# A four-layer graph network on one core: all engine programs written out block by block, tables read in place, and two slot scatters per block moved to a later stage

## Chip, core and metric

One core of a Trainium2 chip runs one program. The metric is the device time of one execution in microseconds. Three runs of the kernel before gave 6082.35, 6094.1 and 6105.55 us; the median is 6094.1 us.

## What is computed

The input is a node table x of 100000 x 128 float32, 25000 edges (src, dst, sorted by dst) and two edge attributes. Four layers follow; each normalises its rows, clips them at zero, sends messages along the edges and adds the result to x:

```python
h = jnp.maximum(_layernorm(x, axis=-1), 0.0)
x = x + _L0_gnn_ref(h, edge_attr_128, edge_index, ...)   # gated sums by target, then a batch norm over all nodes
h = jnp.maximum(_layernorm(x, axis=-1), 0.0)
x = x + _L1_gnn_ref(h, edge_index, edge_attr_2, ...)     # attention, four heads, softmax by target
h = jnp.maximum(_layernorm(x, axis=-1), 0.0)
x = x + _L2_gnn_ref(h, L2_gnn_W, edge_index)             # means by target and by source
h = jnp.maximum(_layernorm(x, axis=-1), 0.0)
x = x + _L3_gnn_ref(h, edge_index, ...)                  # means by target
```

Most nodes have no edge. They go through all layers as plain blocks of 1000 rows ("ticks"); the rows that edges touch are kept apart in slots and put into the output at the end.

## The kernel before

A block is 1000 edges or rows: J = 8 columns of P = 125 partitions. The 25000 edges make 25 blocks (EIT), the nodes 100. The program is a row of stages, each with programs of its own for the five engines, semaphores between them and a barrier behind each:

- **c**: constants, tables of columns (src_i, dst_i, once_i, slot_v, lead_i and so on, [125, 200], one column for each 125 edges).
- **A**: for each edge block the rows of sources and targets are gathered from x (xu, xv), gates, sums over runs of equal targets (class Runs), and the sums for the batch norm over four plain blocks (gram).
- **N, W**: batch norm coefficients; three ticks that fill a pipe.
- **B, C, D**: layers 0 to 2 of the edge rows, with plain blocks through all four layers beside them. B scatters slot numbers (name_sources, then name_leads); C gathers slot numbers and projected rows for the attention; D gathers rows forward and adds sums backward into memory (add_back).
- **E, F**: the last layer of the edge rows, with scatters into the output.

**Order of the work.** Each engine works in its own fixed order. `pipeline` (L400 to L422) takes a list of steps and a place for each, a number of blocks: the integer part says how many turns back the block lies, the fraction sorts the steps within a turn. The first and last turns are written out; the turns between are a hardware loop (`eng.Fori`, L418) whose block number is a register. So semaphore thresholds and table columns come from register arithmetic, and an operand that takes no register (an index column of a gather, a stationary matrix, a scalar column) is first copied from its table into a small tile: src8, once8, slot8, dst8 (L945 to L961), s8, l8, scale4 and shift4 (L1054, L1091, L1111, L1112), the run tables on and ends (`take_rows`, L797 to L800), red8 (L1587), sd8, pu8, slot_s, src8 in C (L1508 to L1524), from8 and idx8 in D (L1784, L1799), lead8 and slot8 in B (L1334 to L1347), put8 (E), from8 and lead8 in F (L2117, L2124). Normalisation factors of the plain blocks are kept in stage A and copied back by VectorE for the ticks (`coef`, L497, L498).

**GpSimd** issues every gather (`gather`, L719) and scatter (`scatter`, L724), one instruction per column of 125 rows. In A a turn is `fetch_sources` (8 gathers) and `fetch_targets` (8 gathers), with a slot scatter behind the columns 2, 5 and 7 of each (NAME_AFTER), six a block (NAMED = 6). The scatters all write the table slot_of, and later ones must win, so each waits until the one before it has landed (`name_slot`, L946 on). The other two columns of a block (J - NAMED) are scattered in B by `name_sources`, again one after the other; then `name_leads` scatters 8 columns a block, which don't depend on each other, but its copy waits for the landing of the block before (L1346). In C a turn is take_slots, source_rows, find_slots, target_rows, 24 gathers; source_rows waits until VectorE has used the rows before (`values`, L1633 to L1640). In D a turn is 8 gathers (`sources`) and four `add_back` steps of two accumulating scatters; each step waits for the landing of the step before (L1803). In F a turn is 8 gathers of the next block and 8 scatters of this one.

**VectorE, ScalarE, TensorE** do statistics (L469 to L478), normalise (L522), transpose (L540) and multiply (L572), and the runs: `carry` (L817), `sums` (L849). The **SP queue** issues all plain loads and stores, each behind a wait of its own.

Of the kernel before, what the change touches and what calls it, by code (L numbers as in the profile page):

```python
# [25 lines left out]
i32 = mybir.dt.int32  # L26
# [88 lines left out]
def gnn_program(nc, x, src_pt, dst_pt, run_last, run_last_before, run_end_before, dst_next_pt, src_row, dst_row, dst_prev_row,  # L115
# [284 lines left out]
    def pipeline(eng, period, steps, count=EIT, tail=0, places=None):  # L400
# [15 lines left out]
        end = max(last, count + first - tail)  # L416
        if end > last:
            with eng.Fori(last, end) as i:  # L418
                for back, _, _, what in steps:
                    what(eng, i - back if back else i)  # L420
        for n in range(end, count + last):
            peeled(n)  # L422

    class Stage:


        def __init__(self, ctx, tag, units, when=None, period=None, gram_bank=None, banks=4):
# [28 lines left out]
            self.s_scales_kept = s("scales_kept") if any(u.kept for u in units) else None  # L456
# [29 lines left out]
        def factors(self, k):  # L486

            return self.u[k].kept or (self.sm[k % NST][:, 5, :], self.off[k % NST][:, :])

        def coef(self, v, i, k):  # L490
            sm, n, u = self.sm[k % NST], self.plan.n, self.u[k]
            if u.known:
                b, back = self.plan.user(k, NST)
                v.wait_ge(self.s_norm, i * (2 * n) + (2 * b + 2 - back * 2 * n + START))
                u.ready(v, i)
                scale, shift = u.known(i)
# [4 lines left out]
            scale, shift = self.factors(k)  # L501
            v.wait_ge(self.s_std, i * full + (before + 1 + START))
            if u.kept:
                v.wait_ge(self.s_scales_kept, START + i)
# [6 lines left out]
        def norm(self, a, i, k):  # L511
            pl, h = self.plan, self.h[k % NH]
            b, back = pl.user(k, NH)
            a.wait_ge(self.s_coef, START + i * pl.n + k + 1)
# [5 lines left out]
            scale, shift = self.factors(k)  # L520
# [63 lines left out]
        def vector(self, ends={}, at={}):  # L584
            steps = []
            for k, w in enumerate(self.when):
                steps.append((*at.get(("coef", k), (w + 1, 0)), lambda v, i, k=k: self.coef(v, i, k)))
                if self.u[k].known is None:
                    steps.append((*at.get(("stats", k), (w, 1)), lambda v, i, k=k: self.stats(v, i, k)))
# [31 lines left out]
    class Tick:  # L621
# [4 lines left out]
        def __init__(self, x0, final, s_x0, s_stored, first, every=1, tag=""):  # L626
# [10 lines left out]
            def norms(i):  # L637
                g = self.block(i) * J if isinstance(i, int) else i * (self.every * J) + self.first * J
                return scale0[:, bass.ds(g, J)], shift0[:, bass.ds(g, J)]
# [46 lines left out]
        def load(self, sp, i):  # L686
# [4 lines left out]
            at = self.block(i) * B if isinstance(i, int) else i * (self.every * B) + self.first * B  # L691
# [39 lines left out]
    def to_rows(c8):  # L731

        return c8[:, :].unsqueeze(2).to_broadcast([P, J, P])
# [26 lines left out]
    NAMED = 6  # L760

    class Runs:
# [5 lines left out]
        def __init__(self, ctx, tag, V, width, s_row, carry_bank, banks, drow=None, stored=None, rows=P + 1):  # L768
# [8 lines left out]
            self.S, self.ends = t("S", [rows, J, P]), t("ends", [P, J * R])  # L777
            self.on, self.kept, self.total = t("on", [R, R]), t("kept", [R, width]), t("total", [P, J, width])
            if drow is not None:
                self.d8 = t("d8", [P + 1, J], i32)  # L780
            self.s_eq, self.s_step = s("equalities_ready"), s("step")
            self.s_carry, self.s_kept, self.s_sum, self.s_total = s("carry_in_psum"), s("carry_kept"), s("sum_in_psum"), s("sum_kept")
            self.s_tail = s("carry_moved")
            self.ch = Chain(self.s_step, 1)
# [12 lines left out]
        def take_rows(self, v, i):  # L797
            v.wait_ge(self.s_carry, START + i)
            DV.tensor_copy(self.on[:, :], goes_on[:, bass.ds(i * R, R)])
            DV.tensor_copy(self.ends[:, :], run_ends[:, bass.ds(i * (J * R), J * R)]).then_inc(self.s_eq, 1)  # L800

        def equalities(self, v, i):
            step = self.ch.start(v, i)
            v.wait_ge(self.s_sum, START + i * self.n)
            v.wait_ge(self.stored, START + i * 32)
            step(DV.tensor_copy(self.d8[:, :], dst_f[:, bass.ds(i * J, J)]))
            v.wait_ge(self.s_row, START + i * 16 + 16)
            DV.tensor_tensor(self.S[0:P + 1], by_tile(self.drow),
                             self.d8[:, :].unsqueeze(2).to_broadcast([P + 1, J, P]), ALU.is_equal)
            self.take_rows(v, i)  # L810

        def carry(self, pe, i):
            pe.wait_ge(self.s_eq, START + i + 1)
            pe.wait_ge(self.s_kept, START + i)
            out_ = self.carry_bank[0:R, :]
            for j in range(J):
                PE_.matmul(out_, self.ends[:, j * R:(j + 1) * R], self.V[0:P, j, :], start=j == 0, stop=False)  # L817
            PE_.matmul(out_, self.on[:, :], self.kept[:, :], start=False, stop=True).then_inc(self.s_carry, 1)  # L818
# [18 lines left out]
        def sums(self, *gs):  # L837
            def do(pe, i):
                if gs[0] == 0:
                    self.moved(pe, i + 1)  # L840
                    if self.drow is None:
                        pe.wait_ge(self.s_row, START + i * 32 + 32)
                for g in gs:
# [26 lines left out]
    with ExitStack() as ctx:  # L870
# [11 lines left out]
        scale4, shift4 = tile("scale4", [P, 4 * J]), tile("shift4", [P, 4 * J])  # L882
        grams = [Unit(f"g{n}", xg[n], gram=True, ready=lambda v, i, n=n: v.wait_ge(s_xg[n], START + i * 32 + 32),
                       kept=(scale4[:, n * J:(n + 1) * J], shift4[:, n * J:(n + 1) * J]))
# [18 lines left out]
        s8, l8 = tile("s8", [P, J], i32), tile("l8", [P, J])  # L903
        later = tile("later", [P, J])
        src8, dst8 = tile("src8", [P, J], i32), tile("dst8", [P, J], i32)
        once8, slot8 = tile("once8", [P, NAMED], i32), tile("slot8", [P, NAMED], i32)
# [3 lines left out]
        counting = Chain(sem_of(ctx, "A_counting_step"), 2)  # L910
# [1313 lines left out]
```

## Time and profile before

| what | value |
|---|---|
| median of three runs | 6094.1 us |
| profiled execution, own time | 6086.83 us |
| its span, first to last instruction | 6085.1 us |
| mean granted TensorE clock | 0.812 of 2.4 GHz |
| busy share PE, PEld, DVE, ACT, POOL | 68, 56, 67, 62, 57% |
| memory read and written | 450.88 and 371.83 MB, 135 GB/s |
| instructions | 110402 |

No engine is busy for more than 68% of the span, and the stages have different limits, so the table has to be read stage by stage. PE is the matrix unit, PEld its weight loads, DVE VectorE, ACT ScalarE, POOL GpSimd. Register, branch and semaphore instructions count as idle.

### The profile page before, as it was taken

The page shows a single profiled execution, that of the slowest core. Times are in us where ns is not written, and L with a number is a line of the kernel's source. Part 1 is how long each engine was busy: PE and PEld are TensorE (multiplying, and loading weights), DVE is VectorE, ACT ScalarE, POOL GpSimd, SP SyncE. Part 2 cuts the span into 40 slices and gives each one's busy share as a digit, 9 for nine tenths or more (in the row PEclk, how much of TensorE's full clock was granted, in tenths as well). Part 3 has the DMA queues.
Part 4 walks back from the last instruction along what each step waited for, and adds up shares of the span by engine and source line. Part 5 has one row for each costly group of instructions (what it writes and reads, how often), then busy time and mean ns, then how long its engine had stood idle before and what let it go on. Part 6 is the DMA issues. An engine that isn't in the chain of part 4 may idle for free. (4 is left out here: it accounts for less than half of the span.)

```text
span 6085.1 us, 110402 instructions
## 1 busy us (share of the span) xinstructions
PE 4141.0 (68%) x25979; PEld 3412.8 (56%) x25979; DVE 4078.8 (67%) x13043; ACT 3758.5 (62%) x9031; POOL 3441.1 (57%) x2855
## 2 busy tenths in 40 slices
PE   2666676668888884777777758888888577732232
PEld 2555555557777773666666657666666466621221
DVE  5777777757777774888888867777777577720111
ACT  2767676658888884666666658888887555510000
POOL 4666666512454303777777725665665354557777
PEclk9888888879999897777777779999999777755555
DMA  3666666516667653334334435556555599832222
GB/s 101 183 187 180 186 184 182 159 48 172 155 156 172 157 157 110 96 107 115 107 107 108 109 100 125 126 115 128 125 118 114 124 237 238 231 93 72 76 73 65
DMA packets 710212, 821.72 MB, mean 135 GB/s; under 512 B 215116, under 2 KB 551209, under 8 KB 710148
## 3 DMA queue, kind: packets, MB, share of 16 engines
q1 hardware_dynamic: 478706, 707.58, 42.1%
q0 software_dynamic: 230944, 113.34, 10.9%
q8 instruction: 19, 0.31, 0.0%
q14 instruction: 45, 0.37, 0.0%
q10 hardware_dynamic: 498, 0.11, 0.0%
HBM read 450.88 MB, written 371.83 MB: 135 GB/s over the span
## 5 line engine op out<-in xcount | busy, mean ns | idle before, releaser
L1805 POOL DMA_INDIRECT back_sums<-D_bs,D_idx x200 | 409.1, 2045 | 348.0 <-DMA back_sums<-D_bs,D_idx 260.5
L522 ACT ACTIVATE D_h<-xl,D_off,D_sm 125x128 f32<-125x128 f32 x1200 | 477.0, 484 | 6.9 <-DVE D_off L507 6.9
L724 POOL DMA_INDIRECT slot_of<-B_slot,B_lead x250 | 319.0, 1276 | 217.2 <-issue 112.2
L2148 DVE TENSOR_SCALAR F_rc<-F_run_total 125x8 f32<-125x8 f32 x25 | 4.3, 171 | 601.2 <-ACT F_run_total L858 601.2
L817 PE MATMUL F_carry<-F_pu,F_run_ends 125*9 125x129 f32 x400 | 89.1, 416 | 431.2 <-DMA F_pu<-proj,F_from 431.2
L724 POOL DMA_INDIRECT out<-E_x4S,E_put x200 | 258.9, 1294 | 204.6 <-issue 196.7
L534 PE MATMUL A_gram<-A_h 125*128 125x129 f32 x1600 | 258.3, 324 | 160.0 <-ACT A_h L522 160.0
L719 POOL DMA_INDIRECT C_pv<-proj,C_sd x200 | 303.2, 1516 | 76.4 <-issue 76.4
L719 POOL DMA_INDIRECT C_ss<-slot_of,C_src x200 | 300.8, 1504 | 76.2 <-issue 53.3
L534 PEld LDWEIGHTS A_gram<-A_h 125*128 125x128 f32 x1600 | 238.3, 232 | 185.5 <-ACT A_h L522 172.7
L719 POOL DMA_INDIRECT D_fu<-fwd,D_from x200 | 270.8, 1354 | 112.2 <-issue 84.0
L823 ACT ACTIVATE F_run_kept<-F_carry 9x129 f32<-9x129 f32 x25 | 6.7, 269 | 525.9 <-PE F_carry L818 525.9
L522 ACT ACTIVATE A_h<-A_xg,A_shift,A_scale 125x128 f32<-125x128 f32 x800 | 318.0, 481 | 21.3 <-DVE A_shift L507 21.2
L719 POOL DMA_INDIRECT C_pu<-proj,C_pu x200 | 255.7, 1278 | 130.2 <-DVE C_run_kept L1640 74.8
L719 POOL DMA_INDIRECT A_xv<-x,A_dst x200 | 273.2, 1366 | 84.6 <-issue 82.7
L817 PEld LDWEIGHTS F_carry<-F_pu,F_run_ends 125*9 125x9 f32 x400 | 51.3, 133 | 464.4 <-issue 438.1
L182 POOL DMA_DIRECT2D scratch<-slot_v x14 | 8.0, 574 | 530.6 <-POOLq L192 506.8
L719 POOL DMA_INDIRECT A_xu<-x,A_src x200 | 255.7, 1278 | 85.4 <-issue 85.1
L719 POOL DMA_INDIRECT F_pu<-proj,F_from x200 | 258.5, 1292 | 77.8 <-issue 53.3
L724 POOL DMA_INDIRECT out<-F_outb,F_lead x200 | 239.8, 1199 | 82.9 <-issue 82.9
L724 POOL DMA_INDIRECT slot_of<-A_slot,A_once x150 | 191.5, 1276 | 164.3 <-DMA slot_of<-A_slot,A_once 125.8
L540 PE MATMUL B_tp<-ident,B_h 125*128 125x125 f32 x1400 | 196.0, 281 | 110.3 <-ACT B_hT L554 86.6
(476 smaller groups left out, 14793.1 us busy)
## 6 DMA issues: line engine op xcount, KB each, us to landing
A_xg<-x SPq DMA_DIRECT2D x100, 448.0 KB
back_sums<-A_zero SPq DMA_DIRECT2D x50, 451.5 KB
D_x<-x SPq DMA_DIRECT2D x50, 448.0 KB
out<-D_final SPq DMA_DIRECT2D x50, 448.0 KB
A_drow<-dst_row SPq DMA_DIRECT2D x25, 492.2 KB
A_srow<-src_row SPq DMA_DIRECT2D x25, 488.3 KB
D_srow<-src_row SPq DMA_DIRECT2D x25, 488.3 KB
E_backD<-back_sums SPq DMA_DIRECT2D x25, 451.5 KB
```

Of the source, the lines that this page charges most:

```text
L182: pool.dma_start(scratch[0:1, :], slot_v[0:1, 0:1]).then_inc(sem, 16)
L522: ins = AC.activation(h[:, j, 0:C], self.u[k].x[:, j, :], ACT.Relu, scale=scale[:, j:j + 1], bias=shift[:, j:j + 1])
L534: ins = PE_.matmul(self.gram_bank[:, 0:CW], h[:, j, 0:C], h[:, j, :], start=False, stop=False)
L540: ins = PE_.transpose(self.tp[half][:, j * P:(j + 1) * P], h[:, half * HALF + j, 0:C], ident[0:P, 0:P])
L719: return GP.indirect_dma_start(out=to, out_offset=None, in_=table, in_offset=bass.IndirectOffsetOnAxis(ap=index, axis=0))
L724: return GP.indirect_dma_start(out=table, out_offset=bass.IndirectOffsetOnAxis(ap=index, axis=0), in_=of, in_offset=None, bounds_check=lim ...
L817: PE_.matmul(out_, self.ends[:, j * R:(j + 1) * R], self.V[0:P, j, :], start=j == 0, stop=False)
L823: AC.activation(self.kept[:, :], self.carry_bank[0:R, :], ACT.Copy).then_inc(self.s_kept, 1)
L1805: GP.indirect_dma_start(out=back[:, :], in_=bs[:, n, :], in_offset=None, compute_op=ALU.add, out_offset=bass.IndirectOffsetOnAxis(ap=idx8[ ...
L2148: step(DV.tensor_scalar(rc8[:, :], runs.total[:, :, C], 1.0, None, ALU.max))
```

## The change

1. `pipeline` has no loop: every turn of every engine is written out, so block numbers, thresholds and addresses are constants. (The parameter tail, which D used, is gone.)
2. Columns are read from the tables where they lie; the small tiles, their copies and the waits that guarded the tiles go, on VectorE and GpSimd. Stage A writes the normalisation factors straight into scale0 and shift0; `norm` (ScalarE) reads them there and itself waits for the tick's load. In C slots are gathered straight into slot_s.
3. NAMED = 4, NAME_AFTER = (3, 7): four slot scatters a block in A, four in B.
4. New places (orders) on all engines of A, C and D; W, B: the same order with the removed steps taken out. C's and D's GpSimd orders in a turn become source_rows, target_rows, find_slots and add 3, add 0, add 1, add 2, sources 0 to 3 (before: add 2, sources 0 to 2, add 3, sources 3, add 0, add 1).

```diff
-    def pipeline(eng, period, steps, count=EIT, tail=0, places=None):
+    def pipeline(eng, period, steps, count=EIT, places=None):
...
-        end = max(last, count + first - tail)
-        if end > last:
-            with eng.Fori(last, end) as i:
-                for back, _, _, what in steps:
-                    what(eng, i - back if back else i)
-        for n in range(end, count + last):
+        for n in range(last, count + last):
             peeled(n)
...
-            if u.known:
...
-                DV.tensor_copy(sm[:, 5, :], scale)
-                DV.tensor_copy(self.off[k % NST][:, :], shift).then_inc(self.s_coef, 1)
-                return
...
-            a.wait_ge(self.s_coef, START + i * pl.n + k + 1)
+            if self.u[k].known:
+                self.u[k].ready(a, i)
+            else:
+                a.wait_ge(self.s_coef, START + i * pl.full(pl.n) + pl.full(k) + 1)
...
-    NAMED = 6
+    NAMED = 4
+    NAME_AFTER = (3, 7)
+
+    def column(t, i, j):
+
+        return t[:, i * J + j:i * J + j + 1]
...
             def fetch_sources(pool, i):
 
-                pool.wait_ge(s_u, FIRST + i * (16 * J))
-                GP.tensor_copy(src8[:, :], src_i[:, bass.ds(i * J, J)]).then_inc(s_cols, 1)
                 pool.wait_ge(s_once, START + i + 1)
-                pool.wait_ge(s_map, FIRST + i * (16 * NAMED))
-                GP.tensor_copy(once8[:, :], once_i[:, bass.ds(i * J, NAMED)]).then_inc(s_cols, 1)
-                GP.tensor_copy(slot8[:, :], slot_v[:, bass.ds(i * J, NAMED)]).then_inc(s_cols, 1)
-                wait_sw(pool, s_cols, START + i * 3 + 3)
...
                 for j in range(J):
-                    gather(xu[:, j, :], x[:, :], src8[:, j:j + 1]).then_inc(s_u, 16)
+                    gather(xu[:, j, :], x[:, :], column(src_i, i, j)).then_inc(s_u, 16)
...
             pipeline(pool, 1, [fetch_sources, fetch_targets],
-                     places=(0.25, 0.75))
+                     places=(0.75, 1.25))
...
-                     places=(1.93, 1.83, 2.26, 2.21, 2.17, 2.36, 2.31, 2.6, 2.55, 2.4, 2.69, 2.45, 2.79, 2.5,
-                             2.12, 0.74, 2.02, 2.64, 2.88, 2.98, 3.07))
+                     places=(3.08, 2.92, 3.38, 3.27, 3.17, 3.52, 3.33, 3.83, 3.58, 3.42, 3.62, 3.48, 3.98,
+                             3.73, 3.23, 0.78, 3.12, 3.88, 4.03, 4.67))
...
             def name_leads(pool, i):
 
-                pool.wait_ge(s_lmap, FIRST + i * (16 * J))
-                GP.tensor_copy(lead8[:, :], lead_i[:, bass.ds(i * J, J)]).then_inc(s_lcols, 1)
-                GP.tensor_copy(slot8[:, :], slot_e[:, bass.ds(i * J, J)]).then_inc(s_lcols, 1)
-                wait_sw(pool, s_lcols, START + i * 2 + 2)
                 for j in range(J):
-                    scatter(slot_of[:, :], lead8[:, j:j + 1], slot8[:, j:j + 1], N - 1).then_inc(s_lmap, 16)
+                    scatter(slot_of[:, :], column(lead_i, i, j), column(slot_e, i, j), N - 1).then_inc(s_lmap, 16)
...
-            pipeline(pool, 1, [target_rows, take_slots, find_slots, source_rows],
-                     places=(0.88, 1.12, 0.62, 1.38))
-            pool.wait_ge(s_cols, START + 2 * EIT)
+            pipeline(pool, 1, [target_rows, find_slots, source_rows],
+                     places=(1.5, 0.83, 2.17))
...
             pipeline(pool, 4, [(p, 0, sources(p)) for p in range(4)] + [(4 + m, 1, add_back(m)) for m in range(J // 2)],
-                     places=(0.19, 0.31, 0.44, 0.69, 1.81, 1.94, 2.06, 2.56))
+                     places=(0.56, 0.69, 0.81, 0.94, 2.19, 2.31, 2.44, 3.06))
...
             def fetch(pool, i):
-                runs.used(pool, i)
-                pool.wait_ge(s_pu, FIRST + i * (16 * J))
-                GP.tensor_copy(from8[:, :], slot_s[:, bass.ds(i * J, J)]).then_inc(s_from, 1)
-                wait_sw(pool, s_from, START + i + 1)
+                if i > 0:
+                    wait_sw(pool, runs.s_sum, START + i * runs.n)
                 for j in range(J):
-                    gather(pu[:, j, 0:C], proj3[:, :], from8[:, j:j + 1]).then_inc(s_pu, 16)
+                    gather(pu[:, j, 0:C], proj3[:, :], column(slot_s, i, j)).then_inc(s_pu, 16)
```

## Rows read from the trace of the kernel before

**Rows 1.** Stages A, B, C, D, E: length, busy per engine (instructions), clock, DMA share, GB/s.

```profile
53.45:1211.00 1157.55, 755.27 (x4454) 609.90 (x4454) 872.12 (x3159) 780.62 (x1851) 741.15 (x655) 0.86 0.64 178
...
1308.00:2358.00 1050.00, 876.07 (x6050) 742.01 (x6050) 790.56 (x2625) 881.45 (x2150) 342.74 (x352) 0.92 0.62 159
2358.00:3613.00 1255.00, 882.86 (x5250) 757.32 (x5250) 975.86 (x2604) 787.83 (x1750) 882.55 (x703) 0.74 0.38 103
3613.00:4816.00 1203.00, 968.40 (x6950) 783.78 (x6950) 887.92 (x3210) 941.53 (x2400) 698.12 (x455) 0.93 0.56 118
4816.00:5382.00 566.00, 401.42 (x2100) 331.05 (x2100) 396.27 (x1052) 273.49 (x650) 264.26 (x226) 0.76 0.85 220
```

**Rows 2.** One block in A, C, D and F, the same columns (PE, PEld, DVE, ACT, POOL).

```profile
602.79:647.44 44.65, 28.68 (x164) 22.45 (x163) 34.87 (x128) 30.77 (x73) 29.42 (x26) 0.85 0.68 184
3004.84:3052.20 47.36, 35.74 (x208) 30.64 (x207) 39.07 (x104) 31.46 (x70) 35.48 (x28) 0.75 0.40 109
4200.88:4245.18 44.30, 39.17 (x282) 31.61 (x282) 35.39 (x128) 37.92 (x98) 26.86 (x19) 0.96 0.59 128
5688.20:5715.39 27.19, 7.93 (x34) 5.66 (x34) 3.13 (x7) 1.64 (x4) 20.36 (x19) 0.50 0.28 75
```

**Rows 3.** Timeline of POOL in stage A: start, us, instruction, [idle before it <-what ended it].

```profile
614.87 1.38 POOL L724 DMA_INDIRECT slot_of<-A_slot,A_once  x1 [1.38 <-DMA slot_of<-A_slot,A_once]
...
621.30 1.23 POOL L724 DMA_INDIRECT slot_of<-A_slot,A_once  x1 [1.87 <-DMA slot_of<-A_slot,A_once]
...
645.82 0.22 POOL L948 COPY A_once<-once_i 125x6 int32 x1 [1.29 <-DMA slot_of<-A_slot,A_once]
```

**Rows 4.** POOL groups, 300 to 900 us of A: count | busy us, mean ns | idle before.

```profile
L719 POOL DMA_INDIRECT A_xv<-x,A_dst x108 | 147.9, 1370 | 46.1 <-issue 44.6 <-DMA slot_of<-A_slot,A_once 1.5
L719 POOL DMA_INDIRECT A_xu<-x,A_src x108 | 138.8, 1285 | 45.6 <-issue 45.3 <-DMA slot_of<-A_slot,A_once 0.3
L724 POOL DMA_INDIRECT slot_of<-A_slot,A_once x81 | 103.6, 1279 | 88.7 <-DMA slot_of<-A_slot,A_once 72.1 <-issue 16.6
```

**Rows 5.** DVE groups, the same stretch and columns: a gather's user, a copy.

```profile
L469 DVE BATCH_NORM_STATS2 A_st<-A_xv 125x6 f32<-125x128 f32 x104 | 21.4, 279 | 40.8 <-DMA A_xv<-x,A_dst 40.8
...
L1111 DVE COPY scale<-A_scale 125x32 f32 x13 | 2.1, 163 | 0.0
```

**Rows 6.** The slot scatters of stage B: first and last start, then two timeline rows.

```profile
L724 POOL DMA_INDIRECT slot_of<-B_slot,B_lead x250: 1184/1190/2228, 1322.4 to 2073.0; - x125
...
1568.35 1.21 POOL L724 DMA_INDIRECT slot_of<-B_slot,B_lead  x1 [0.97 <-POOL B_slot L1347]
...
1586.15 1.03 POOL L1346 COPY B_lead<-lead_i 125x8 int32 x1 [6.14 <-DMA slot_of<-B_slot,B_lead]
```

**Rows 7.** POOL gather groups, 2600 to 3400 us of C, columns as in rows 4.

```profile
L719 POOL DMA_INDIRECT C_pv<-proj,C_sd x136 | 208.1, 1530 | 52.0 <-issue 52.0
...
L719 POOL DMA_INDIRECT C_pu<-proj,C_pu x136 | 175.3, 1289 | 95.3 <-DVE C_run_kept L1640 59.0 <-issue 36.3
```

**Rows 8.** Timeline of POOL in stage D, columns as in rows 3.

```profile
4211.85 1.98 POOL L1805 DMA_INDIRECT back_sums<-D_bs,D_idx  x1 [6.71 <-DMA back_sums<-D_bs,D_idx]
...
4215.33 0.97 POOL L1784 COPY D_from<-slot_s 125x8 int32 x1
...
4245.17 1.98 POOL L1805 DMA_INDIRECT back_sums<-D_bs,D_idx  x1 [3.72 <-DMA back_sums<-D_bs,D_idx]
```

**Rows 9.** Timeline of POOL in stage F, columns as in rows 3.

```profile
5702.18 1.24 POOL L724 DMA_INDIRECT out<-F_outb,F_lead  x1 [1.13 <-issue]
...
5715.38 1.81 POOL L719 DMA_INDIRECT F_pu<-proj,F_from  x1 [0.97 <-POOL F_from L2117]
```

**Rows 10.** The queues that bring instructions (packets, MB), and the loops' branches on PE.

```profile
q8 instruction: 19, 0.31, 0.0%
q14 instruction: 45, 0.37, 0.0%
...
L418 PEldq COMPARE_BRANCH  x147: 76/208/229, 167.1 to 6061.7; - x147
```

More of the change, by code:

```diff
@@ L637, in norms @@
             def norms(i):
-                g = self.block(i) * J if isinstance(i, int) else i * (self.every * J) + self.first * J
-                return scale0[:, bass.ds(g, J)], shift0[:, bass.ds(g, J)]
+                g = self.block(i) * J
+                return scale0[:, g:g + J], shift0[:, g:g + J]
             def loaded(v, i):
@@ L690, in load @@
             wait_sp(sp, s.s_xh, i * s.plan.adders + (s.plan.added(self.k[0]) - s.plan.adders + START))
-            at = self.block(i) * B if isinstance(i, int) else i * (self.every * B) + self.first * B
+            at = self.block(i) * B
             split_load(sp, self.x0, x[bass.ds(at, B), :].rearrange("(p j) c -> p j c", j=J), self.s_x0)
@@ L1089, in do @@
                     v.wait_ge(s_crd, START + i)
[L1090 to L1091 removed]
                     step(DV.reciprocal(a_, halves(runs.total, half)[:, :, 0:C]))
                     for j in range(half * HALF, half * HALF + HALF):
[L1094 removed]
+                        ins = DV.scalar_tensor_tensor(out=agg[:, j, :], in0=runs.total[:, j, C:2 * C], scalar=column(leads, i, j),
                                                       in1=agg[:, j, :], op0=ALU.mult, op1=ALU.mult)
@@ L1662, in _ @@
                      + [self_logits, logits, maxima, exponents,
-                        values, runs.take_rows, finish],
-                     places=(0.93, 0.78, 1.43, 1.12, 0.97, 1.52, 1.18, 1.02, 1.62, 1.23, 1.73, 1.48, 1.38,
-                             0.07, 0.33, 0.57, 0.68, 0.88, 0.82, 1.27))
+                        values, finish],
+                     places=(1.25, 1.14, 1.81, 1.36, 1.19, 1.92, 1.53, 1.42, 2.03, 2.31, 1.86, 1.69, 0.08,
+                             0.47, 0.64, 0.75, 0.97, 1.58))
         @block.scalar
@@ L1770, in gnn_program @@
         pl = st.plan
-        ch = {n: Chain(sem("step_" + n), c) for n, c in (("source", 3), ("finish", 3), ("mask", 1))}
+        ch = {n: Chain(sem("step_" + n), c) for n, c in (("source", 2), ("finish", 3))}
         start_semaphores()
@@ L1898, in _ @@
             pipeline(v, st.period, st.vector({**ticks[0].ends(), **ticks[1].ends()})
-                     + [runs.take_rows, same_source, finish, mask], tail=3,
-                     places=(1.4, 1.33, 1.67, 1.52, 1.44, 1.71, 1.63, 1.56, 1.87, 1.79, 1.98, 1.9, 1.83, 2.1,
-                             2.02, 1.94, 2.25, 2.17, 2.06, 2.37, 2.29, 2.48, 0.75, 1.6, 2.21, 1.13))
+                     + [same_source, finish, mask],
+                     places=(0.98, 0.89, 1.28, 1.11, 1.02, 1.37, 1.24, 1.15, 1.46, 1.59, 1.5, 1.41, 1.72, 1.63,
+                             1.54, 1.85, 1.76, 1.67, 1.93, 2.07, 1.33, 1.8, 1.2))
         @block.scalar
@@ L1947, in targets @@
                 pe.wait_ge(s_lr, START + i * 16 + 16)
+                pe.wait_ge(runs.s_kept, START + i + 1)
                 pe.wait_ge(s_Bs, START + i * len(GROUPS))
@@ L2154, in finish @@
                 DV.tensor_tensor(outb[:, :, :], meanb[:, :, :], x4d[:, :, :], ALU.add).then_inc(s_res, 1)
-            pipeline(v, 1, [(0, 0, runs.take_rows), (0, 1, finish)])
+            pipeline(v, 1, [(0, 0, finish)])
         @block.scalar
```

229 lines of the change are left out of this document (82 added, 147 removed).

## The prediction

> **What bounds the kernel now.** The busy shares of the whole span name no engine, so I cut the span into stages first. [Rows 1] show how far the limits differ: in A, DVE is busy for 872 of 1158 us, in B ScalarE for 881 of 1050, in C DVE for 976 of 1255, in D PE for 968 of 1203, and E keeps the DMA engines busy for 0.85 of its time. Then I took one block out of the steady part of A, C, D and F [rows 2]: 44.65, 47.36, 44.30 and 27.19 us. What ends a block was read from GpSimd's timeline and from the waits.
>
> *Stage A* is GpSimd's chain, although POOL is busy for only 29.4 of 44.65 us. Between two slot scatters lie two or three gathers, and a scatter lands later than they take: 614.87 to 621.30 is 6.43 us, 1.87 of it waiting; the copy of once_i waits 1.29 us more for the last landing [rows 3]. In 13.5 blocks the landings cost 72.1 us [rows 4], 5.3 a block. DVE then waits for the gathers (40.8 us for xv alone [rows 5]), so it follows.
>
> *Stage C* is a loop between GpSimd and DVE: the source gathers wait until DVE has used the rows before, 59.0 us in 17 blocks [rows 7]. *Stage D* is GpSimd again: pairs of accumulating scatters, each pair waiting for the pair before to land, 3.72 and 6.71 us here [rows 8]. *Stage F* alternates eight gathers and eight scatters, with the gathers' landing and TensorE's sums in the loop. *Stage B* is matrix work with everything of GpSimd beside it.
>
> **The change, part by part.** The sum is made against the profiled execution, 6086.8 us (span 6085.1 and 1.7 around it); the median of the runs lies 7.3 us higher. There are 25 blocks in a stage.
>
> *Register arithmetic and branches.* A turn of the loop costs PE's sequencer 208 ns [rows 10], and it runs while queued matmuls execute. Every engine has work queued when its loop turns. I take 0; the cover is the queue, and without it 147 turns of 208 ns would give 31 us, once. The Trainium skill (Runtime: NRT & Kernel Launch, Instruction fetch mechanics) says that a taken branch to code outside the fetched window stalls for a fetch, and full unrolling is preferred for that. The trace doesn't agree for these loops: the instruction queues moved 64 packets in the whole run [rows 10]. By the rule the gain would be far larger (last rival); the sum goes by the row.
>
> *Stage A, GpSimd.* Two scatters and three to four copies leave each block. With the idle time that their groups show beside landings [rows 4], 8 xv gathers cost 8 x (1.370 + 0.41), 8 xu gathers 8 x (1.285 + 0.42) and four scatters 4 x (1.279 + 0.20): 14.3 + 13.6 + 5.9 = 33.8 us. Four gathers now lie between two scatters, some 6.9 us beside the scatter's own 1.3, more than the 6.43 of [rows 3]: few landings are waited for. So GpSimd no longer sets 44.65.
>
> *Stage A, DVE.* Seven copies of about 0.163 us [rows 5] go: 34.87 [rows 2] becomes 33.7. Now DVE is the fullest, with GpSimd as full, ScalarE at 30.8, and DMA engines at 0.68 x 44.65 = 30.4. No stage keeps its fullest engine busy all the time: B has ScalarE at 0.84 [rows 1], D's block PE at 39.17 / 44.30 = 0.88 [rows 2]. In between, 0.86, gives 33.7 / 0.86 = 39.2 us a block and 25 x 5.45 = **136 us** less. Ends: 33.8 (GpSimd never waits; 271 us less) and 44.65 (0). I choose near the middle because the single row buffers xu and xv still need gathers, landing, statistics and the sum x + h in a row.
>
> *Stage B.* 50 more scatters, each waiting for the one before. 50 took from 1322.4 to 1568.35 [rows 6], 4.92 us each, so 100 take 492. The 200 lead scatters took until 2073.0, 505 us; without the copies and their waits (6.14 us in [rows 6]) they take less. At worst 1322 + 492 + 505 = 2319, before the stage's end at 2358: hidden by the matrix work, and if B were 39 us shorter they would show. Two copies of 0.16 us leave DVE, and it stops waiting for a tick's load at that place: **8 us**, between 0 and 20.
>
> *Stage C.* 16 gathers of slots and targets at 1.530 + 0.382 and 8 of sources at 1.289 + 0.267 [rows 7] make 30.6 + 12.4 = 43.0 us; the copies (four of 0.2 us) and the 3.5 us wait are the rest of 47.36. In the new order DVE takes the logits before the finish of the block before, so the loop through the single buffer pu shortens by that finish. DVE's 39.07 lose five copies (0.9): 38.2 / 0.88 = 43.4. Both ways agree; with one restart left I take 43.7, 25 x 3.66 = **92 us**; ends 43.0 (109) and 47.36 (0).
>
> *Stage D.* The new GpSimd order puts three pairs after a pair (add 3, 0, 1, 2), where before only two followed directly and a source step lay between 3 and 0. A pair with its wait is 4.26 + 3.72 = 7.98 to 4.26 + 6.71 = 10.97 us [rows 8]; three of these, the last pair (4.6) and 8 gathers of 1.66 (13.3) make 41.8 to 50.8, the middle 46.3. The block of [rows 2] has 44.30, the stage's mean is 1203 / 25 = 48.1 with its ends in it. The copies go, among them one of 0.97 us. I take **10 us**; ends 60 less and 100 more. ScalarE's back sums wait for these scatters too; it has 37.92 of 44.30, so some room.
>
> *Stage E.* The copy, its wait for the landing and the dispatch behind it leave the scatter loop, but the DMA engines stand at 0.85 [rows 1]: **10 us**, 0 to 30. *Stage F.* Before the gathers go a copy and a dispatch of 0.97 us, before the scatters 1.13 us [rows 9]. The second saving is lost: the scatters end just when TensorE's sums do, and the gathers wait for those sums. Of the first a dispatch remains: 0.45 us a block, **11 us**, 5 to 30.
>
> *Ends of the stages.* The steps reach up to 1.2 turns further in A (places to 4.89, from 3.68): at most 47 us of filling and draining if places were times; waits decide, I take **10 us more**. Loads and stores on SP are the same in number; only their order changes.
>
> Sum: 136 + 8 + 92 + 10 + 10 + 11 - 10 = 257 us; 6086.8 - 257 = 5830, and 7 more against the median: **5840 us**.
>
> **The rivals.** About 0.5% (30 us) is what a measurement of this kernel can tell from no change.
>
> *Half of it.* The waits come back as waits for ScalarE's normalisation and for gathers that land later once DMA is denser: A at 42.5 (54 us less), C at 45.9 (37 less), the rest 0: 6003. For it: DVE's waits are spread over several partners already. Against: with GpSimd's chain gone, 44.65 has no cause left.
>
> *All of it.* A at 36, C at 43.0, D at its short end, E and F at theirs: 216 + 109 + 60 + 30 + 30 = 445, 5650.
>
> *Slower: instructions are fetched too late.* The trace shows 64 instruction packets for programs that hold each stage's block some 4 to 5 times (first turns, loop, last turns). Written out 25 times they need about 64 x 25 / 4.5 = 355, 291 more. If an engine stood still for each as long as GpSimd for a serial scatter (4.92 us, the nearest row of a full round trip), and a quarter fell on the engine that binds, 73 x 4.92 = 358 us come on top: 5840 + 358 = 6198. It decides from 257 / 73 = 3.5 us a packet on. Against it: first and last turns are written out already, and DVE's idle time there has a partner named. The same page of the Trainium skill says that the fetch of straight code runs ahead of the engine; no run here shows yet how far that holds for whole stages.
>
> *No difference.* DVE's order or the DMA engines hold A and C where they are and D loses what E and F gain: 6094.
>
> *A fetch at each loop turn, now gone* (that page's rule): if 147 turns had each held the binding engine for 4.92 us, 723 us more would go: 5117. No row shows these fetches.
>
> **How the numbers follow.** Forecast 0.62, half 0.21, all 0.05, slower 0.07, no difference 0.04, the page's rule 0.01. Faster by over 0.5%: 0.62 + 0.21 + 0.05 + 0.01 = 0.89; within: 0.04; slower: 0.07. The forecast's own range, from the ends of A and C together, is 5740 to 5930. The range reaches up to 6005 to take in the half case, and down to 5720 for part of the full one.
>
> **What would show it.** Right: POOL's waits for slot_of landings in A fall from 5.3 to under 1.5 us a block; A's block is 38 to 41 us, C's 43 to 45, D's within 2 us of now, F's 26.5 to 27; B's slot scatters end before B's matrix work; the instruction queues have some 300 to 450 packets and no engine waits for them. Wrong: unexplained idle time on DVE or PE at regular distances, D's block above 49, B ending with GpSimd, or A's block staying above 42.

## The result, and the profile after

The changed kernel took 6021.5 us in the median of four runs (6006.64 to 6056.8) beside 6097.05 for the kernel before: a ratio of 0.9887, interval 0.9839 to 0.9934. The interval stays below 1, so it is faster, by 1.1%, where 5840 was forecast with a range that ended at 6005. The profiled execution took 6006.6 us (span 6004.9), 80 less than that of before; 257 less had been worked out. In the changed kernel a gather stands at L706 and a scatter at L711.

First the stages A, B, C, D, E and F of the changed kernel, the columns as in [rows 1]:

```profile
53.57:1093.10 1039.53, 766.75 (x4454) 626.53 (x4454) 841.70 (x2984) 776.33 (x1850) 622.77 (x505) 0.85 0.74 199
1184.40:2222.50 1038.10, 860.42 (x6050) 728.53 (x6050) 776.54 (x2576) 879.25 (x2150) 392.72 (x302) 0.93 0.64 162
2222.50:3457.50 1235.00, 890.21 (x5250) 728.48 (x5250) 949.72 (x2479) 776.98 (x1750) 844.40 (x603) 0.77 0.41 106
3457.50:4763.65 1306.15, 1001.64 (x6950) 808.05 (x6950) 869.21 (x3010) 929.66 (x2400) 681.51 (x405) 0.89 0.47 110
4763.65:5344.50 580.85, 416.36 (x2100) 341.63 (x2100) 393.41 (x1052) 273.67 (x650) 292.30 (x201) 0.71 0.84 215
5344.50:6004.90 660.40, 184.09 (x850) 131.35 (x850) 72.24 (x102) 41.07 (x100) 504.06 (x402) 0.56 0.30 76
```

All runs below are cut in the same way, each stage from its first instruction to the next one's. For the kernel before that gives, from A to F, 1158, 1055, 1255, 1203, 564 and 701 us. So A, C and F gave 118, 20 and 40 us, B 17, N and W together 5, and **D took 103 more**, E 17 more. Every engine is busy for no longer in D than before, apart from TensorE (33 us more, its weight loads 24; the mean granted clock there is 0.89, before 0.93), and the share of the DMA engines fell from 0.56 to 0.47: D does the same work and waits more. TensorE's 33 us are not the reason: in run e9 below it is busy for 1005 us too, in a D of 1220.

One steady block of A, C, D and F, beside [rows 2]:

```profile
616.42:656.82 40.40, 31.16 (x180) 25.87 (x179) 33.51 (x120) 31.07 (x76) 24.58 (x21) 0.84 0.76 204
2948.71:2994.27 45.56, 37.15 (x211) 30.18 (x210) 37.84 (x100) 31.16 (x70) 34.34 (x25) 0.76 0.44 115
4016.44:4068.21 51.77, 40.36 (x281) 32.12 (x281) 35.22 (x124) 37.71 (x99) 27.14 (x17) 0.90 0.48 111
5628.20:5653.94 25.74, 6.82 (x34) 4.54 (x34) 3.02 (x5) 1.64 (x4) 20.87 (x16) 0.62 0.31 79
```

Stage A's GpSimd groups answer to [rows 4]:

```profile
L706 POOL DMA_INDIRECT A_xu<-x,src_i x122 | 151.9, 1245 | 97.2 <-DVE A_a0S L1041 64.6 <-issue 31.4 <-DMA slot_of<-slot_v,once_i 0.6
L706 POOL DMA_INDIRECT A_xv<-x,dst_i x120 | 145.9, 1216 | 108.8 <-issue 108.5 <-DMA slot_of<-slot_v,once_i 0.3
L711 POOL DMA_INDIRECT slot_of<-slot_v,once_i x61 | 76.4, 1253 | 21.6 <-issue 17.3 <-ACT A_h L509 3.4 <-DMA slot_of<-slot_v,once_i 1.0
```

Over these three rows the landings of slot scatters cost 1.9 us in 15 blocks, where they cost 73.9 in 13.5 before [rows 4]. What GpSimd waits for now is VectorE's use of the rows before (64.6 us): GpSimd follows VectorE.

In stage D, GpSimd's timeline shows the new order. One pair of adding scatters waits 11.22 us for the pair before, the next eight gathers run without a pause, then come pairs that wait for 3.90 and 11.05 us:

```profile
4011.87 1.99 POOL L1737 DMA_INDIRECT back_sums<-D_bs,D_idx  x1 [11.22 <-DMA back_sums<-D_bs,D_idx]
...
4016.44 1.26 POOL L706 DMA_INDIRECT D_fu<-fwd,slot_s  x1 [0.30 <-issue]
...
4030.10 2.01 POOL L1737 DMA_INDIRECT back_sums<-D_bs,D_idx  x1 [0.30 <-issue]
...
4038.33 1.99 POOL L1737 DMA_INDIRECT back_sums<-D_bs,D_idx  x1 [3.90 <-DMA back_sums<-D_bs,D_idx]
...
4053.65 1.99 POOL L1737 DMA_INDIRECT back_sums<-D_bs,D_idx  x1 [11.05 <-DMA back_sums<-D_bs,D_idx]
```

The DMA view says when the queues are full. Its first line is the busy share of the DMA engines, in tenths, for 40 slices of the window, the second what they moved. First the changed kernel from 3998 to 4045 us, then the kernel before from 4198 to 4246:

```profile
DMA  9966999895100043441122111111033430002899
GB/s 278 155 144 157 175 312 193 260 338 227 59 0 0 0 27 31 29 76 21 41 69 46 24 41 39 28 44 29 27 8 39 24 37 6 0 4 10 141 291 233
```

```profile
DMA  4000268889899977411296759999663200143400
GB/s 41 12 0 0 13 128 250 179 163 189 306 247 223 270 262 80 46 19 40 54 266 214 148 204 278 231 266 149 135 112 71 54 0 0 3 35 23 46 8 0
```

After, the bulk loads run from 3998 to 4010 and again from 4042, just while GpSimd waits bare (with nothing of its own to issue) for the landing of pairs, and only 21 to 76 GB/s move beside its eight gathers (4016 to 4029). Before, the loads ran from 4203 to 4233, beside one waiting pair (6.71 us) and then beside the gathers (4217 to 4227), and the next pairs landed in quiet (3.72 us) [rows 8].

The whole of D shows the same. Each wait for the pair before was set beside the share of the DMA engines that plain loads and stores (queue q1) took since that pair's second scatter. Under a tenth, the wait is 3.7 to 4.1 us in all 27 cases after, 3.7 to 4.0 in 27 before. Over half, it is 5.4 to 11.4 us, 8.0 in the mean, in 46 cases after, and 7.0 in the mean in 20 before. So 26 more landings fall beside loads; ten waits are over 10 us, none before.

The instruction queues brought 484 packets, a little more than the 300 to 450 forecast:

```profile
q8 instruction: 214, 3.51, 0.3%
q14 instruction: 270, 2.21, 0.1%
```

### The profile page after: what moved, and what is told of

Its sections match the earlier page's. It is cut to its first block and busy times, and to the rows that moved or that the text cites. A ratio compares the mean times of both kernels' runs of the same rounds, so it can differ in the third digit from the quotient of the medians.

```text
span 6004.9 us, 89299 instructions
## 1 busy us (share of the span) xinstructions
PE 4181.5 (70%) x25979; PEld 3413.2 (57%) x25979; DVE 3982.6 (66%) x12437; ACT 3729.3 (62%) x9030; POOL 3340.4 (56%) x2430
## 5 line engine op out<-in xcount | busy, mean ns | idle before, releaser
L711 POOL DMA_INDIRECT slot_of<-slot_v,once_i x200 | 252.0, 1260 | 419.8 <-DMA slot_of<-slot_v,once_i 360.6
L711 POOL DMA_INDIRECT out<-E_x4S,E_outs x200 | 291.7, 1459 | 284.6 <-DVE E_x4S L1994 157.5
L706 POOL DMA_INDIRECT slot_s<-slot_of,src_i x200 | 320.6, 1603 | 62.0 <-issue 60.7
L706 POOL DMA_INDIRECT C_pu<-proj,slot_s x200 | 254.4, 1272 | 177.4 <-DVE C_run_kept L1581 123.4
L509 ACT ACTIVATE A_h<-A_xg,shift,scale 125x128 f32<-125x128 f32 x800 | 318.1, 482 | 55.4 <-PE A_gram L521 31.6
L706 POOL DMA_INDIRECT A_xu<-x,src_i x200 | 251.3, 1257 | 154.5 <-DVE A_a0S L1041 97.5
L706 POOL DMA_INDIRECT A_xv<-x,dst_i x200 | 243.6, 1218 | 164.2 <-issue 160.1
L706 POOL DMA_INDIRECT D_fu<-fwd,slot_s x200 | 272.6, 1363 | 90.2 <-issue 62.1
L711 POOL DMA_INDIRECT slot_of<-slot_e,lead_i x200 | 265.1, 1326 | 96.8 <-issue 90.1
L706 POOL DMA_INDIRECT F_pu<-proj,slot_s x200 | 263.6, 1318 | 83.7 <-issue 60.4
L706 POOL DMA_INDIRECT C_pv<-proj,slot_d x200 | 267.8, 1339 | 61.0 <-issue 61.0
L711 POOL DMA_INDIRECT out<-F_outb,lead_i x200 | 239.3, 1197 | 64.7 <-issue 60.6
```

Of the source, the lines that this page charges most:

```text
L509: ins = AC.activation(h[:, j, 0:C], self.u[k].x[:, j, :], ACT.Relu, scale=scale[:, j:j + 1], bias=shift[:, j:j + 1])
L706: return GP.indirect_dma_start(out=to, out_offset=None, in_=table, in_offset=bass.IndirectOffsetOnAxis(ap=index, axis=0))
L711: return GP.indirect_dma_start(out=table, out_offset=bass.IndirectOffsetOnAxis(ap=index, axis=0), in_=of, in_offset=None, bounds_check=lim ...
```

## The experiments

Twelve kernels; ratios are to runs of the kernel before on the same chip. "New" is the changed kernel. Stage lengths in us, from the profiled execution of each:

| run | ratio | A | B | C | D | E | F |
|---|---|---|---|---|---|---|---|
| before | 1 | 1158 | 1055 | 1255 | 1203 | 564 | 701 |
| new | 0.9887 | 1040 | 1038 | 1235 | 1306 | 581 | 660 |
| e1 before, loops written out | 0.9991 | 1153 | 1043 | 1228 | 1204 | 604 | 697 |
| e2 new, D: GpSimd's places old | 0.9759 | 1040 | 1050 | 1236 | 1232 | 600 | 658 |
| e3 new, D: all places old | 0.9665 | 1042 | 1038 | 1231 | 1182 | 593 | 657 |
| e4 new, C: all places old | 0.9852 | 1038 | 1047 | 1220 | 1314 | 595 | 659 |
| e5 new, A: all places old | 0.9919 | 1059 | 1046 | 1228 | 1291 | 592 | 657 |
| e6 new, six scatters | 1.0024 | 1134 | 1039 | 1221 | 1321 | 605 | 661 |
| e7 new, two row buffers in E | 0.9818 | 1041 | 1046 | 1227 | 1299 | 546 | 656 |
| e8 new, two row buffers in C | 0.9786 | 1039 | 1046 | 1175 | 1310 | 603 | 659 |
| e9 new, D: all but GpSimd's old | 0.9717 | 1041 | 1034 | 1229 | 1220 | 597 | 655 |
| e10 e3, e7 and e8 together | 0.9494 | 1042 | 1049 | 1179 | 1188 | 548 | 667 |
| e11 e10, adds between gathers | 0.9490 | 1042 | 1027 | 1168 | 1193 | 548 | 664 |
| e12 e10, C's places old | 0.9576 | 1042 | 1029 | 1219 | 1178 | 547 | 659 |

Where a run leaves a stage of the changed kernel as it is, its length repeats within 5 us in A, 15 in C and F, 25 in B and E (581 is E's shortest; 592 to 605 the others), 30 in D. Smaller steps are not read, and B is not read at all. The kernel before and e1 have one profile each.

### e1: nothing but the loops

```diff
-        end = max(last, count + first - tail)
-        if end > last:
-            with eng.Fori(last, end) as i:
-                for back, _, _, what in steps:
-                    what(eng, i - back if back else i)
-        for n in range(end, count + last):
+        for n in range(last, count + last):
             peeled(n)
```

> The kernel before with nothing changed but the loops: every turn of every engine is written out; copies, tiles, scatters and places stay. Theory one (the loop itself was free, as the prediction costed it at 0): the time is that of the kernel before within 0.5%, 6070 to 6125 us, with each stage within 10 us of its length before and some 450 to 550 instruction packets that nobody waits for. Rival (turning the loop cost the binding engines time): 30 us or more below the kernel before, with F, whose chain is a serial one, shorter by some 20 us. Second rival (fetching the written-out code hurts, above all in stage E where the DMA engines are 0.85 busy): E longer by 15 us or more, as E is in the changed kernel, with every fifth block some 4 us longer.

Ratio 0.9991, interval 0.9977 to 1.0006: no difference in the whole, as the first theory had it, but its stages within 10 us didn't come: C is 27 us shorter, E 41 longer. **The register arithmetic was not free** where VectorE lies in the loop that sets the block. In ten blocks of C the trace of the kernel before has 669 register operations on VectorE's instruction stream, 31.0 us together, and 10 loop branches, 0.6 us; this run has none. GpSimd's wait for VectorE's values fell from 35.1 us to 12.0. First the kernel before, then this run, 2600 to 3073 us:

```profile
POOL C_pu L719 <- DVE C_run_kept L1640: 35.1, 10, 4.1
```

```profile
POOL C_pu L714 <- DVE C_run_kept L1635: 12.0, 8, 2.9
```

E is the second surprise. Its 41 us are the size that the second rival gave for late instructions, but not its sign: every fifth block is some 4 us longer than the others in the kernel before too. GpSimd's and VectorE's timelines of one block, first of the kernel before:

```profile
4966.05 1.61 POOL L724 DMA_INDIRECT out<-E_x4S,E_put  x1 [2.10 <-issue]
4967.97 1.19 POOL L724 DMA_INDIRECT out<-E_x4S,E_put  x1 [0.30 <-issue]
...
4966.62 1.22 DVE L2049 TENSOR_TENSOR E_selfS<-E_selfS,E_backS 125x1024 f32<-125x1024 f32 x1
4968.04 1.22 DVE L2054 SCALAR_TENSOR_TENSOR E_x3S<-E_selfS,E_x2S 125x1024 f32<-125x1024 f32 x1 [0.19 <-DVE E_selfS L2049]
```

and of e1:

```profile
4976.84 1.65 POOL L719 DMA_INDIRECT out<-E_x4S,E_put  x1 [2.06 <-DVE E_x4S L2062]
4978.80 2.20 POOL L719 DMA_INDIRECT out<-E_x4S,E_put  x1 [0.30 <-issue]
...
4977.45 1.23 DVE L2044 TENSOR_TENSOR E_selfS<-E_selfS,E_backS 125x1024 f32<-125x1024 f32 x1
4978.71 1.23 DVE L2049 SCALAR_TENSOR_TENSOR E_x3S<-E_selfS,E_x2S 125x1024 f32<-125x1024 f32 x1
```

Before, a register operation and a semaphore left 0.19 us between VectorE's two operations; the second scatter began 0.07 us ahead of x3S and took 1.19 us. Written out, x3S follows at once, begins 0.09 us ahead of the scatter, and the scatter takes 2.20. The same happens once more in the block, with x3D. Over the stage, 43 of e1's 200 scatters take over 2 us, each of them begun while x3S, x3D or selfD runs; before, 8 of 200 do. All 200 together take 294 us, before 259. Scatters that begin during x4S or x4D, one of whose two inputs is TensorE's sum (E_mm), take 1.19 to 1.20 us before, in e1 and in the changed kernel. In the changed kernel's E the first four blocks have one stretched scatter each and take 20.3 to 20.5 us; most of the later ones have two and take 21 to 23. The stretched two make 2 us in a loop that closes: VectorE's next x4S waits for the landing of these scatters (123.0 us in the stage, 27.6 before), and the median block goes from 20.3 to 22.3 us. The Trainium skill (SBUF — State Buffer, Who interferes with whom) says that a VectorE instruction with two memory inputs contends with a GpSimd instruction that reads memory, and that the order of issue decides which of the two blocks. These rows agree for GpSimd, which pays 1.0 us as the second; VectorE as the second pays next to nothing (x3S took 1.22 us behind the scatter, 1.23 ahead of it).

### e2, e3, e9: stage D's places

Four corners: GpSimd's order new or old, the other engines' places new or old.

```diff
             pipeline(pool, 4, [(p, 0, sources(p)) for p in range(4)] + [(4 + m, 1, add_back(m)) for m in range(J // 2)],
-                     places=(0.56, 0.69, 0.81, 0.94, 2.19, 2.31, 2.44, 3.06))
+                     places=(0.19, 0.31, 0.44, 0.69, 1.81, 1.94, 2.06, 2.56))
```

This is e2; e9 puts back the lists of SP, VectorE, ScalarE and TensorE instead, e3 all five.

> The changed kernel with only GpSimd's places in stage D put back (add 2, sources 0 to 2, add 3, sources 3, add 0, add 1 in a turn). Theory one (three pairs of adding scatters behind a pair, with all eight gathers after them, made D 103 us longer): D falls from 1306 us to between 1160 and 1230, the whole to about 5900 to 5950 us; the step from add 2 to add 3 has gathers in it again, and only two steps of a block wait bare for a landing. Rival (the other engines' new places and the bulk loads that they start beside the adding scatters made it longer): D stays above 1270 and the step from add 1 to add 2 stays above 11 us.

> The changed kernel with all places of stage D, on all five engines, put back to those of the kernel before. Theory one (GpSimd's order alone is the cause): D is within 20 us of the run that puts back GpSimd's order alone. Rival (places of the other engines are the cause, or both together): D near 1190 us here, and at least 40 us longer where GpSimd's order alone is put back. By both theories D ends some 10 to 30 us under the 1203 us of the kernel before, since the copies are gone, and the whole run is near 5900 us.

> The changed kernel with the places of stage D put back on SP, VectorE, ScalarE and TensorE, while GpSimd keeps its new order (add 3, 0, 1, 2, then sources 0 to 3). This is the fourth corner: D took 1306 us with all places new, 1232 with GpSimd's old, 1182 with all old. Theory one (two causes that add up: 74 us from GpSimd's order, 50 from the other places, which start bulk loads beside the adding scatters): D between 1235 and 1275. Rival (the parts only work together, GpSimd's order being made for the new places): D at 1300 or above. Second rival (GpSimd's order costs only where the loads run beside it): D below 1210.

D: 1306 with all new, 1232 with GpSimd's old, 1220 with the others' old, 1182 with all old. Each alone gives 74 and 86 us, both 124, not 160. So e2 is 2 us above its band, with two bare landings a block as its theory had it; e3's rival came, 50 us below e2; and e9 lies 15 below its first theory and 10 above its second rival. There are two causes. That in part they act on the same waits is the likely reading of the missing 36 us, but D repeats only within 30. GpSimd's wait for landings over the whole stage, in the changed kernel, e2, e9 and e3 (260.5 before):

```profile
POOL back_sums L1737 <- DMA back_sums<-D_bs,D_idx: 476.1, 74, 11.4
```

```profile
POOL back_sums L1737 <- DMA back_sums<-D_bs,D_idx: 376.4, 51, 14.5
```

```profile
POOL back_sums L1737 <- DMA back_sums<-D_bs,D_idx: 380.7, 74, 9.6
```

```profile
POOL back_sums L1737 <- DMA back_sums<-D_bs,D_idx: 309.4, 64, 8.8
```

With GpSimd's new order 74 landings are waited for, with the old one 51 and 64; with the new places of the others the longest wait is 11.4 and 14.5 us, with the old ones 9.6 and 8.8. So the order decides how many landings are waited for bare, the other places what the DMA engines do meanwhile.

### e4, e8, e12: stage C

```diff
-                if i > 0:
-                    wait_sw(pool, s_V, START + i)
+                if i > 1:
+                    wait_sw(pool, s_V, START + i - 1)
                 for j in range(J):
-                    gather(pu[:, j, :], proj1[:, :], column(slot_s, i, j)).then_inc(s_pu, 16)
+                    gather(pu[i % 2][:, j, :], proj1[:, :], column(slot_s, i, j)).then_inc(s_pu[i % 2], 16)
```

This is e8. e4 is the changed kernel with C's old places (source_rows waits for its slots in each block there, as take_slots did); e12 has both, with e10's other changes.

> The changed kernel with all places of stage C, on all engines, put back to those of the kernel before (the order of GpSimd's steps included, and its wait for the slots ahead of every block's source rows). C took 1255 us before and 1235 in the changed kernel. Theory one (the loop through the single row buffer pu, from its gathers to VectorE's values, sets the block, and the new places left it in being): C between 1215 and 1250, since only the copies and the dispatch behind them are gone. Rival (the removed copies alone would give the 92 us forecast, and the new places gave it back): C at 1180 or below. Second rival (the places gave the 20 us, the copies nothing): C at 1255 or above.

> The changed kernel with two buffers for stage C's source rows (pu), used in turn, and a semaphore for each: source_rows waits for the values of two blocks before, not one. C took 1255 us before and 1235 in the changed kernel (45.5 us a block). Theory one (the loop through pu, from its gathers over logits, maxima, exponents and values back to the gathers, sets the block): GpSimd no longer waits for VectorE's values, the block falls to 42 to 43.5 us, C to between 1140 and 1185. Rival (VectorE's own order and its wait for TensorE's turned maxima set it, GpSimd only follows): C at 1215 or above, and the wait of GpSimd only moves to the gathers of the target rows.

e4: C 1220, inside the first theory's band and 1 us below the shortest C of the changed kernel; neither the copies nor the places moved much. The loop can be read from one block of the changed kernel:

```profile
2994.27 1.20 POOL L706 DMA_INDIRECT C_pu<-proj,slot_s  x1 [4.21 <-DVE C_run_kept L1581]
...
3010.80 1.22 DVE L1529 TENSOR_TENSOR C_z<-C_pu,C_pv_kept 125x1024 f32<-125x1024 f32 x1
...
3032.88 0.19 DVE L1566 TENSOR_TENSOR C_mf<-C_R,C_ls 125x32 f32<-125x32 f32 x1 [3.07 <-PE C_R L1661]
...
3038.39 0.27 DVE L1581 TENSOR_TENSOR C_run_kept<-C_run_kept,C_ex 9x128 f32<-9x128 f32 x1
3039.56 1.20 POOL L706 DMA_INDIRECT C_pu<-proj,slot_s  x1 [3.94 <-DVE C_run_kept L1581]
```

From the first gather to the logits 16.5 us, to the end of the values 27.9, to the next gather 0.9: 45.3, the whole block. e8 opens it: C 1175, and from 2600 to 3073 us the only wait of GpSimd for another engine is this one:

```profile
POOL C_pv L706 <- ACT C_pv_kept L1614: 6.9, 2, 4.6
```

So 60 us lay in that one buffer.

> As the run with all four, with stage C's places also put back to those of the kernel before (two row buffers stay). With one buffer the old places gave 1220 against 1221 to 1235 of the new. Theory one (with the loop through the buffer open, GpSimd's 24 gathers of 1.4 and 0.3 us, 41 to 42 us a block, set C, whatever the places): C between 1150 and 1185, as with the new places. Rival (the old order, made for the loop, holds C up): C at 1205 or above.

C 1219: the rival. With the loop open the old places cost 40 us, which one buffer had hidden. GpSimd then waits for ScalarE's copy of the target rows (C_pv_kept), 42.6 us in the same stretch, and nowhere for its slots.

### e5, e6: stage A

e5 puts back A's places; e6 is two constants:

```diff
-    NAMED = 4
-    NAME_AFTER = (3, 7)
+    NAMED = 6
+    NAME_AFTER = (2, 5, 7)
```

> The changed kernel with all places of stage A, on all engines, put back to those of the kernel before; four slot scatters and tables read in place stay. A took 1158 us before and 1040 in the changed kernel. Theory one (four scatters instead of six broke GpSimd's chain, and that is what the 118 us are): A between 1030 and 1085. Rival (without the new places the other engines hold the block near its old length, their order being made for it): A at 1110 or more. The other stages stay as in the changed kernel.

> The changed kernel with six slot scatters a block in stage A again, behind the columns 2, 5 and 7, and two in B. Theory one (a scatter's landing takes longer than the two or three gathers between two scatters, so GpSimd's chain sets the block): A goes back to between 1110 and 1160 us, with GpSimd waiting some 4 to 6 us a block for landings of slot scatters. Rival (the places or the removed copies shortened A): A stays under 1075. B stays within 10 us of the 1038 of the changed kernel by both, since its scatters are hidden.

Both as the first theory had it: with six scatters A is 1134, with the old places 1059. So of A's 118 us, some 95 hang on the number of scatters and 19 on the places. In e6 the landings are waited for again, over 300 to 900 us:

```profile
L711 POOL DMA_INDIRECT slot_of<-slot_v,once_i x82 | 106.1, 1294 | 109.2 <-DMA slot_of<-slot_v,once_i 65.9 <-issue 18.4 <-ACT A_h L509 15.1
```

### e7: stage E

```diff
+        x4S = [x4b["S"], tile("x4S1", [P, J, C])]
...
-                        v.wait_ge(s_out, FIRST + i * (16 * J))
+                        v.wait_ge(s_out[i % 2], FIRST + i // 2 * (16 * J))
```

> The changed kernel with two buffers for stage E's rows of sources (x4S), used in turn, and a semaphore for each, so that VectorE's next block need not wait for the landing of this block's scatters. E took 564 us before, 581 in the changed kernel and 604 where the kernel before had nothing but its loops written out. Theory one (the loop VectorE's rows, eight scatters, landing, VectorE's next rows sets the block, and two scatters of each block are stretched from 1.2 to 2.2 us because VectorE's operations of two memory inputs start with them): the loop has room for both here, the block falls to about 20 us and E to between 530 and 565. Rival (fetching instructions through busy DMA engines holds E up): E stays between 575 and 605.

E is 546 us, 35 under the changed kernel and 18 under before, with the code still written out: late instructions were not what held E. (18 is less than E repeats by, but e10, e11 and e12, with the same two buffers, have 547 and 548.) VectorE no longer waits for the landing of these scatters, and its longest waits within the blocks are now for TensorE:

```profile
DVE E_x4S L1997 <- PE E_mm L559: 43.7, 23, 7.1
DVE E_x4D L1997 <- PE E_mm L559: 42.6, 28, 2.6
```

### e10, e11: together

> The changed kernel with all of stage D's places put back, two row buffers in C and two in E. If the stages don't act on each other, the lengths of the single runs add up: 53.6 for the constants, A 1040, N and W 92, B 1043, C 1175, D 1182, E 546, F 657, together 5789 us, and the time is between 5765 and 5815. If a stage's gain hung on what ran before it, it is 5840 or more.

5794.4 us, ratio 0.9494 (0.9474 to 0.9513), where 5789 had been added up: the stages show no effect on each other.

e11 changes GpSimd's places in D once more:

```diff
-                     places=(0.19, 0.31, 0.44, 0.69, 1.81, 1.94, 2.06, 2.56))
+                     places=(0.19, 0.44, 0.56, 0.81, 1.69, 1.94, 2.06, 2.31))
```

> As the run with all four, but GpSimd's order in D goes add 2, sources 0, add 3, sources 1 and 2, add 0, sources 3, add 1, so that three of the four landings have two to four gathers beside them. Theory one (a pair's landing, 8 to 10.5 us, is waited for bare wherever pair follows pair: two pairs in the old order, three in the new): one bare landing is left, the block goes from 44 towards 41 us, and D from 1182 to between 1110 and 1165. Rival (with GpSimd's waits gone TensorE, busy for 0.87 of D, and the later gathers hold the block): D between 1170 and 1200.

D 1193, the rival. The waits for landings fell from 309.4 us in e3 to 136.7, and the gathers, spread over the block, now wait for TensorE's sums instead:

```profile
POOL D_fu L706 <- PE D_T L833: 172.8, 23, 25.9
POOL back_sums L1738 <- DMA back_sums<-D_bs,D_idx: 136.7, 38, 4.4
```

5787.9 us, ratio 0.9490 (0.9473 to 0.9506), can't be told from e10. Both beat the kernel before by 5% and the changed one by about 4%.

## Why the prediction was wrong

The sign and the stages that gain were right; the size was not. Of 257 us, 80 came. Against the forecast, D cost 113 more, C 72, E 27 and A 18 (10 of it were set down for filling); F gave 29 more, B 9 and N and W 5. Had either D or C come as forecast, the time would have ended inside the range.

- **D is the step that failed.** "Three of these, the last pair and 8 gathers make 41.8 to 50.8, the middle 46.3": the order was seen, and a landing priced from one quiet wait (3.72 us) and one loaded one (6.71). Beside the block of 44.30 that middle makes D 50 us longer and the upper bound 162; the 10 us of gain, and the end of 100 more, follow from neither. The block took 51.8, above the upper bound, with waits of 3.90, 11.05 and 5.71 us: loads begin where the pairs now stand, and 46 of 74 waits have them beside (8.0 us in the mean). The prediction moved GpSimd's steps past one another and didn't ask where SP's loads would fall. Its own sign of being wrong, a block above 49, came. With its own end of 100 us more the sum would have been 5950, in the range. e2, e9 and e3 show both parts.
- **C**: "Both ways agree" was the error. GpSimd's gathers (43.0) and VectorE's share (43.4) are sums of work; the block was the length of a loop, 45.3 us, which neither sum holds. The text named the loop and shortened it by VectorE's finish, but didn't add up what was left. e8 shows that the missing wait was there: with it gone the forecast's 1163 (25 x 3.66 off 1255) is nearly reached, 1175.
- **A** came as worked out: GpSimd's landing waits went (under 1.5 us a block forecast, 0.13 measured), the block is 40.4 for 39.2. How near that is is partly luck: the share of 0.86 was borrowed from other stages, and VectorE is busy for 33.51 of 40.40, 0.83. VectorE isn't alone in setting the block: the divide waits for TensorE's correction (36.1 us in 15 blocks), GpSimd for VectorE.
- **Register arithmetic at 0** was right in the sum and wrong in C, where 27 us went with the loops: PE's branch was priced, and not VectorE's register operations. The 41 in E that cancel them go with starting times: the scatters alone are 35 us longer there. Of C's 20 us in the changed kernel, the loops alone would give more than all.
- **E**: the 10 us for copy and dispatch were taken with the DMA engines as the bound. They were not quite that, as e7 moves the same bytes in 18 us less than before; the loop through x4S became the bound.
- **F**: 40 for 11. "The second saving is lost" was wrong: a block went from 27.19 to 25.74, so the copies ahead of the gathers and ahead of the scatters both counted. GpSimd is now the chain, 16 instructions with 0.3 us between them; why TensorE's sums end earlier too wasn't tried.
- **B**: its slot scatters end at 2053 us, long before 2222, hidden as forecast; its 17 us are within what the stage repeats by.
- **The rivals**: "half of it" came nearest (6003), but not for its reason; A gave more than it had there, and D, which it held at 0, took the rest. Late instructions, the rival on the slower side, didn't come: 484 packets, and E is shorter in e7 than before, with its code written out. The Trainium skill (Runtime: NRT & Kernel Launch, Instruction fetch mechanics) says that the fetch of straight code runs ahead of the engine, and these runs agree, as they show no time lost to the 484 packets. The same section's rule on taken branches would have shown as a gain in e1, whose ratio is 0.9991.

## What to carry to other kernels

Before a sum of work is used as a block's new length, add up every loop through a single buffer, from the first fetch to the release: here C and E were such loops, and a second buffer was worth 60 and 35 us. When scatters that wait for their landing are moved, look at where the bulk loads will stand, on the DMA view: the same scatter's wait was 3.7 to 4.1 us in quiet and 5.4 to 11.4 beside loads. And a change that rewrites all stages at once should be timed stage by stage: its best 158 us (A and F) and its worst 120 (D and E) nearly hid each other.

## What had not been expected of the hardware

- 0.16 us in the start of an operation decided 1.0 us: a scatter that begins 0.09 us behind a VectorE operation of two memory inputs took 2.20 us, 0.07 ahead of one 1.19. Over E, the same 200 scatters went from 259 us to 292 in the changed kernel.
- Register arithmetic, which no engine was seen to wait for, took 3.1 us a block on VectorE's instruction stream in C; without the loops a block of C was 1.1 us shorter, and E was longer.
- 484 instruction packets in place of 64 cost no time that these runs can show, even in E, whose DMA engines are 0.84 to 0.89 busy.
